# Between two transformer layers: order of the loads, and which engine splits biases and computes norm factors

## The diff under test

SyncE now issues Wk, the context tile, the two biases and Wv, then the first eight tiles of results, then Wq, the other eight tiles, and Wo. Wq and Wo count on the semaphore `in_wq`, and TensorE waits for both (and so for the load of Wo) before the first Q projection. GpSimd, once the stores and the first four loads have landed, splits the biases with the same operations, fills ONE3 and NEG, and releases the V projection. It then computes mean and rstd of each quad with its helper `scale`, nine operations on 100x4 each; VectorE's `variance`, the bias split and its wait for `rstd` leave this stage, and VectorE's `apply` waits for `scaled`. Three pairs of semaphores are merged into one each, with counts that go on from layer 0.

```diff
             sp.wait_ge(sem("tokens_out0"), 16 * NQ)
             expert0(E0 - 1)
 
-            def results_back(l, top, nb):
+            def results_back(l, top, nb, tiles=range(NT)):
 
                 for par in range(2):
                     n = len([i for i in range(nb) if i % 2 == par])
                     sp.wait_ge(sem(f"y_out{l}_{par}"), 16 * n)
                 rows = YS[l][0:NTOK * top].rearrange("(u p) d -> p u d", p=TQ)
                 step = 1 if l == 0 else 2
-                for t in range(0, NT, step):
+                for t in tiles[::step]:
                     if l == 0 and t >= 8:
                         sp.wait_ge(sem("y_used0"), top * ((t - 8) // 2 * 2 + 2))
                     load(results(l, t, step)[0:TQ], rows[:, t * top:(t + step) * top, :], f"y_back_{t // step % 8}")
 
             sp.wait_ge(sem("y_ready0"), NB0)
 
-            for i, n in enumerate(["Wq_w", "Wk_w", "Wv_w", "Wo_w"]):
-                wload([WQ, WK, WV, WO][i], a["L1_xattn_" + n], "in_w4b", KD)
+            wload(WK, a["L1_xattn_Wk_w"], "in_w4b", KD)
+            ctx_tile(0, 0, "in_ct0b")
             load(BC[0], a["L1_xattn_Wv_b"].partition_broadcast(P), "in_w4b")
             load(BC[1], a["L1_xattn_Wo_b"].partition_broadcast(P), "in_w4b")
-            ctx_tile(0, 0, "in_ct0b")
-            results_back(0, TOP0, NB0)
+            wload(WV, a["L1_xattn_Wv_w"], "in_w4b", KD)
+            results_back(0, TOP0, NB0, range(8))
+            wload(WQ, a["L1_xattn_Wq_w"], "in_wq", KD)
+            results_back(0, TOP0, NB0, range(8, NT))
+            wload(WO, a["L1_xattn_Wo_w"], "in_wq", KD)
             ctx_tile(1, 1, "in_ct1b")
             for e in range(PRE1):
                 expert1(e, "in_e0")
...
                 pool.wait_ge(sem("rows_known"), 2 * l + 2)
                 for i in range(nb - 2):
 
-                    pool.wait_ge(sem(f"xt_done{l}"), i + 1)
+                    pool.wait_ge(sem("xt_done"), NB0 * l + i + 1)
                     fetch(i + 2)
                     if i >= lag:
                         store(i - lag)
...
 
             for i in range(2):
                 nc.gpsimd.memset(VP[i], 0.0).then_inc(sem("vp_filled"), 1)
+            for i in range(2):
+                pool.wait_ge(sem(f"y_out0_{i}"), 16 * (NB0 // 2))
+            pool.wait_ge(sem("in_w4b"), 16 * 4)
+            br, w = BVO[0:96], ar(A_BC, 2 * D)[0:96]
+            link(nc.gpsimd.tensor_scalar(ONE3[0:96], CST[0:96, C_PE:C_PE + 1].to_broadcast([96, P]), 0.0, None,
+                                         ALU.is_equal))
+            link(nc.gpsimd.tensor_copy(br, w))
+            link(nc.gpsimd.tensor_tensor(w, w, br, ALU.subtract))
+            link(nc.gpsimd.tensor_copy(br[32:64], w[32:64]))
+            link(nc.gpsimd.tensor_copy(br[64:96], w[64:96]))
+            link(nc.gpsimd.tensor_tensor(w[64:96], w[64:96], br[64:96], ALU.subtract))
+            link(nc.gpsimd.tensor_copy(br[64:96], w[64:96]))
+            nc.gpsimd.tensor_scalar(NEG, IDN, -1.0, None, ALU.mult).then_inc(sem("wo_added1"), 1)
             for q in range(NQ):
-                rstd(11 + q, q * QUAD, QUAD)
+                scale(q, 4 * NT)
 
 
 
...
             pool.wait_ge(sem("tg_ready"), 1)
             for b in range(NT):
                 head_weights(b, b % 2, True, b + 2 < NT, b // QUAD - 1 if b in (4, 8, 12) else None)
-            rstd(11 + NQ, 3 * QUAD, QUAD)
-
-            pool.wait_ge(sem("ln_var"), 12 + NQ)
+            rstd(11, 3 * QUAD, QUAD)
+
+            pool.wait_ge(sem("ln_var"), 12)
             v = MV[0:TQ, 3 * QUAD:NT, 1]
             nc.gpsimd.tensor_tensor(v, v, half, ALU.pow).then_inc(sem("ln_rstd"), 1)
             tile_codes(1, TOP1, NB1)
...
             dve.wait_ge(sem("ln_rstd"), 2)
             apply(3, U, BC[2], BC[3])
 
-            def three_parts(br, w):
-
-                link(nc.vector.tensor_copy(br, w))
-                link(nc.vector.tensor_tensor(w, w, br, ALU.subtract))
-                link(nc.vector.tensor_copy(br[32:64], w[32:64]))
-                link(nc.vector.tensor_copy(br[64:96], w[64:96]))
-                link(nc.vector.tensor_tensor(w[64:96], w[64:96], br[64:96], ALU.subtract))
-                link(nc.vector.tensor_copy(br[64:96], w[64:96]))
-
-
             dve.wait_ge(sem("tg_ready"), 1)
             for q in range(NQ):
                 if q:
...
 
             def norm_between(q):
 
-                dve.wait_ge(sem("bn_done"), 4 * NT + QUAD * (q + 1))
-                variance(q * QUAD, QUAD)
-                if q == 0:
-                    dve.wait_ge(sem("in_w4b"), 16 * 6)
-                    link(nc.vector.tensor_scalar(ONE3[0:96], CST[0:96, C_PE:C_PE + 1].to_broadcast([96, P]), 0.0, None,
-                                                 ALU.is_equal))
-                    three_parts(BVO[0:96], ar(A_BC, 2 * D)[0:96])
-                    link(nc.vector.tensor_scalar(NEG, IDN, -1.0, None, ALU.mult))
-
-                    nc.vector.memset(TMP[:, 0, 0:1], 0.0).then_inc(sem("wo_added1"), 1)
                 if q:
-                    dve.wait_ge(sem("ln_rstd"), 10 + q)
+                    dve.wait_ge(sem("scaled"), 2 * (NQ - 1) + q)
                     apply(q - 1, X)
 
             combine(0, TOP0)
-            dve.wait_ge(sem("ln_rstd"), 10 + NQ)
+            dve.wait_ge(sem("scaled"), 2 * (NQ - 1) + NQ)
             apply(NQ - 1, X)
 
 
...
 
             dve.wait_ge(sem("bn_done"), 6 * NT)
             variance(3 * QUAD, QUAD)
-            dve.wait_ge(sem("ln_rstd"), 11 + NQ)
+            dve.wait_ge(sem("ln_rstd"), 11)
             q3 = slice(3 * QUAD, NT)
             mean, var, rs = MV[0:TQ, q3, 0], MV[0:TQ, q3, 1], RS[0:TQ, q3]
             fa, fc, fd = (ST6[0:TQ, q3, c] for c in (0, 2, 3))
             link(nc.vector.tensor_tensor(var, var, rs, ALU.mult))
             link(nc.vector.tensor_tensor(var, var, rs, ALU.mult))
             nc.vector.tensor_scalar(var, var, EPS, None, ALU.add).then_inc(sem("ln_var"), 1)
-            dve.wait_ge(sem("ln_rstd"), 12 + NQ)
+            dve.wait_ge(sem("ln_rstd"), 12)
             link(nc.vector.tensor_tensor(fa, rs, var, ALU.mult))
             for t in range(3 * QUAD, NT):
                 nc.vector.tensor_scalar(XN[0:TQ, t, :], X[0:TQ, t, :], MV[0:TQ, t, 0:1], ST6[0:TQ, t, 0:1],
...
                     if g == 0:
                         pe.wait_ge(sem(f"k_evac{l}"), 2)
                         pe.wait_ge(sem(f"v_evac{l}"), 3)
+                        pe.wait_ge(sem("in_wq"), 16 * 3)
                     q_proj(l, n, g)
 
                 pe.wait_ge(sem(f"q_evac{l}"), 2 * NQ)
...
             y_proj(0, off, 4, 4096, BR0, 3 * F0, (NB0 - 1) % 2)
 
 
-            pe.wait_ge(sem("in_w4b"), 16 * 6)
+            pe.wait_ge(sem("in_w4b"), 16 * 4)
             pe.wait_ge(sem("in_ct0b"), 16)
             attn_start(1, 3, lambda g: 3 * NQ + 1 + g + 1)
 
...
```

More of the change, by code:

```diff
@@ L707, in xt_evac @@
             def xt_evac(l, i, par):
-                act.wait_ge(sem(f"xt_done{l}"), i + 1)
+                act.wait_ge(sem("xt_done"), NB0 * l + i + 1)
                 if l:
@@ L714, in xt_evac @@
                     ins = nc.scalar.activation(wk(512 + par * D, D), PS[:, 4, 0:D], ACT.Identity)
-                ins.then_inc(sem(f"xt_evac{l}"), 1)
+                ins.then_inc(sem("xt_evac"), 1)
             def y_evac(l, i, par, wait):
@@ L1226, in onehot @@
                 nc.vector.tensor_copy(OHX[0:96, slot, :], OHB[0:96, bass.ds(i, 1)].to_broadcast([96, P])).then_inc(
-                    sem(f"oh_ready{l}"), 1)
+                    sem("oh_ready"), 1)
             def blocks0(i, par, more):
@@ L1780, in x_transpose @@
                     ins = nc.tensor.transpose(PS[:, 4, c * P:(c + 1) * P], wk(par * D + c * P, P), IDN)
-                ins.then_inc(sem(f"xt_done{l}"), 1)
+                ins.then_inc(sem("xt_done"), 1)
             def row(o, n):
@@ L1797, in ab0 @@
                 off = expert_of(i, E0, W0)
-                pe.wait_ge(sem("xt_evac0"), i + 1)
-                pe.wait_ge(sem("oh_ready0"), i + 1)
+                pe.wait_ge(sem("xt_evac"), i + 1)
+                pe.wait_ge(sem("oh_ready"), i + 1)
                 if not first:
@@ L1995, in ab1 @@
                 off = expert_of(i, E1, W1)
-                pe.wait_ge(sem("xt_evac1"), i + 1)
-                pe.wait_ge(sem("oh_ready1"), i + 1)
+                pe.wait_ge(sem("xt_evac"), NB0 + i + 1)
+                pe.wait_ge(sem("oh_ready"), NB0 + i + 1)
                 if not first:
```

## The computation

```python
x = x + tanh(g_xattn[0]) * L0_xattn(_layernorm(x), ctx, ...)
x = x + tanh(g_ffn[0]) * L0_ffn(_layernorm(x), ...)      # 8 experts, top 2
x = x + tanh(g_xattn[1]) * L1_xattn(_layernorm(x), ctx, ctx, ...)
x = x + tanh(g_ffn[1]) * L1_ffn(x, ...)                  # 16 experts, top 4

def _layernorm(x, axis=-1, eps=1e-05):
    m = mean(x); v = var(x)
    return (x - m) / sqrt(v + eps)

def L0_ffn(x):
    topv, topi = top_k(x @ gate_w + gate_b, 2)
    probs = softmax(topv)
    out = sum over e of (probs * (topi == e)).sum(-1)[..., None] * expert(x, e)

def L1_xattn(query, key, value):
    Q, K, V = query @ Wq.T + Wq_b, key @ Wk.T + Wk_b, value @ Wv.T + Wv_b
    attn = softmax(Q K^T / 4, axis=1)       # over the 16 heads
    return (attn @ V) @ Wo.T + Wo_b
```

## Where the time went without the edit

| | |
|---|---|
| time, median of 3 | 1594.48 us (1593.47 to 1598.95) |
| the profiled execution | 1591.27 us, span 1589.5 us |
| PE busy | 1352.3 us (85%) |
| DVE busy | 873.4 us (55%) |
| POOL busy | 545.3 us (34%) |
| ACT busy | 501.6 us (32%) |
| chain that ended last | PE 60%, DVE 27%, issue 5%, DMA 3% |

### Profiler output for the unedited kernel

The page is one execution under the profiler, slowest core; times in us unless marked ns, Lnnn a source line. Parts: engine busy times, 40 slices in busy tenths (PEclk is TensorE's granted clock), DMA queues, the critical chain, the costliest instruction groups (busy, mean ns, idle before and its releaser), DMA issues.

```text
span 1589.5 us, 26382 instructions
## 1 busy us (share of the span) xinstructions
PE 1352.3 (85%) x9414; PEld 838.7 (53%) x9415; DVE 873.4 (55%) x1758; ACT 501.6 (32%) x1075; POOL 545.3 (34%) x528
## 2 busy tenths in 40 slices
PE   6999999999937999999995799898998328999970
PEld 3666666665634555555553455565655314666640
DVE  4566666527571000000004699999999594555536
ACT  2333333322112222222221333343433213444430
POOL 4233130301012111111111166767676324555540
PEclk9999999999958999999997899999998558999995
DMA  9200010030080000000004500000010501222226
GB/s 279 62 20 19 19 28 19 2 104 27 21 288 24 23 23 23 26 20 26 23 17 131 178 20 20 20 20 20 20 31 1 178 2 60 79 76 79 79 80 183
DMA packets 62413, 94.10 MB, mean 59 GB/s; under 512 B 6672, under 2 KB 43352, under 8 KB 62352
## 3 DMA queue, kind: packets, MB, share of 16 engines
q1 hardware_dynamic: 53040, 67.81, 13.6%
q0 software_dynamic: 9312, 25.44, 5.3%
HBM read 75.59 MB, written 17.63 MB: 59 GB/s over the span
## 4 chain that ended last, share of the span: by engine, by line
PE 60%; DVE 27%; issue 5%; DMA 3%; SPq 2%; POOL 1%; ACT 1%; DVEq 0%; POOLq 0%; ACTq 0%
PE PS L1793 7%; PE PS L2002 7%; PE PS L1805 7%; PE PS L1834 7%; DVE head_max L1322 5%; DVE work L1298 4%; PE PS L1521 3%; PE PS L1683 3%; PE PS L1437 3%; PE PS L1448 3%; DVE work L1299 3%; PE PS L1671 2%; PE PS L1582 2%; PE PS L1542 2%; DVE arena L1329 2%
## 5 line engine op out<-in xcount | busy, mean ns | idle before, releaser
L499 POOL TENSOR_TENSOR arena<-arena,head_sum 121x800 f32<-121x800 f32 (+1 forms) x96 | 185.5, 1953 | 121.9 <-DVE head_sum L1306 121.4
L366 POOL DMA_INDIRECT work<-tokens,token_of_row x97 | 94.2, 971 | 273.0 <-PE PS L1780 257.7
L1233 DVE TENSOR_TENSOR work<-work,PS 128x512 f32<-128x512 f32 x32 | 22.0, 688 | 233.4 <-PE PS L1805 233.4
L373 POOL DMA_INDIRECT pairs_y<-work,pair_of_row x97 | 95.7, 987 | 142.9 <-ACT work L721 142.0
L938 DVE TENSOR_REDUCE neg_max<-PS 100x2 f32<-100x722 f32 x128 | 114.7, 907 | 53.7 <-PE PS L1521 52.6
L1793 PE MATMUL PS<-arena,work 128*128 x516 | 130.5, 385 | 0.0
L2002 PE MATMUL PS<-arena,work 128*128 x260 | 123.9, 599 | 0.0
L1805 PE MATMUL PS<-arena,work 128*128 x256 | 121.5, 596 | 0.0
L1834 PE MATMUL PS<-arena,work 128*128 x256 | 115.1, 592 | 0.0
L1437 PE MATMUL PS<-arena 128*128 128x361 f32 x256 | 97.0, 515 | 18.6 <-DMA arena<-in_ctx_t 9.9
L1521 PE MATMUL PS<-arena 32*100 32x361 f32 x512 | 107.6, 499 | 3.5 <-DVE neg_max L938 1.7
(11 more groups left out here) (282 smaller groups left out, 2538.9 us busy)
## 6 DMA issues: line engine op xcount, KB each, us to landing
arena<-in_L_ffn_w SPq DMA_DIRECT2D x40, 512.0 KB, 8.7
arena<-in_ctx_t SPq DMA_DIRECT2D x32, 361.0 KB, 3.0
arena<-in_L_ffn_wg SPq DMA_DIRECT2D x8, 1024.0 KB, 8.1
arena<-pairs_y SPq DMA_DIRECT2D x8, 800.0 KB
arena<-in_L_ffn_w SPq DMA_DIRECT2D x16, 256.0 KB, 8.9
tokens<-arena SPq DMA_DIRECT2D x8, 400.0 KB
work<-pairs_y SPq DMA_DIRECT2D x16, 200.0 KB
arena<-in_L_xattn_w SPq DMA_DIRECT2D x2, 1024.0 KB, 9.7
```

Of the source, the lines that this page charges most:

```text
L373: nc.gpsimd.indirect_dma_start(out=YS[l], out_offset=bass.IndirectOffsetOnAxis(ap=PAIR[:, i:i + 1], axis=0), in_=wk(3584 + (i % 2) * D, D) ...
L499: nc.gpsimd.tensor_tensor(e, e, r.to_broadcast([kn, H, TQ // 2]), ALU.mult).then_inc(sem("p_done1"), 1)
```

## On the chip

Run time stayed within half a per cent, down by 0.43%.

| | before | after |
|---|---|---|
| time, median of 11 runs each | 1591.25 us (1587.11 to 1598.95) | 1584.61 us (1579.59 to 1589.17) |
| ratio after to before | | 0.9957, 95% interval 0.9942 to 0.9973 |
| the profiled execution, its span | 1591.27 us, 1589.5 us | 1579.59 us, 1577.7 us |

What follows compares the result with a forecast made beforehand. The prediction took VectorE's chain ahead of the third quad's transposes as the bound between the layers. VectorE's relief of 8.9 us plus 2.0 for load order minus 0.5 for Wo gave about 10.4 us: 1584 us, range 1579 to 1589.5.

Steps and rivals of the forecast that it cites:

- VectorE's chain sets the end here: Between the layers, each microsecond VectorE saves before the third quad's transposes, which waited 3.50 us, is one of the end.
- The variance: VectorE between the layers: 1.3 us per quad leaves, four times by the third quad's apply, saving 5.1 us.
- a little more: Q projections between the layers: a warmer TensorE could add to the gain; no size given.
- The bias split: VectorE between the layers: splitting the biases leaves it, saving 3.8 us.
- GpSimd's work: Between the layers: bias split of 5 to 6 us, done as first quad's statistics are, and factors; none expected on path.
- The factors of a quad: GpSimd between the layers: about 3.3 us per quad, needed some 5 us on except for the last; off the path.
- The order of the loads: Start of the between-layers stretch: Wq and Wo, 512 KB, go behind; VectorE's first combine gains 2.4 us, counted as 2.0.
- Wo's late landing: Before the first Q projection: Wo landing late gives back 0.5 us.
- the danger that was named: Wo lands among expert weights; Q projections start near 890, attention about 9 us later, 1603 us; chance of slower 0.03.
- The sum: Whole gain between the layers: 8.9 + 2.0 - 0.5, about 10.4 us, giving 1584 us.

## Looking back

### Why the prediction was nearly right in the time, and where its sum was not

**What the change did.** The main cause of the gain is that VectorE no longer computes the mean and variance of the four quads between the layers; GpSimd does, beside the power that it computed already. With only that put back on VectorE the kernel took 0.9983 of the time before (0.9966 to 1.0001), where the whole change takes 0.9957 (0.9942 to 0.9973), and 0.9945 (0.9924 to 0.9966) in a second comparison. The first two intervals overlap a little, but all five comparisons of kernels with this work on GpSimd gave 0.9926 to 0.9957, and the two with it on VectorE (the whole change without this move, and the order of the loads alone) 0.9983 and 0.9996. The profiles show it plainly: with it put back, the stretch from the first weight's load to the first scores was 51.7 us, against 43.4 with the change and 54.9 before, 8.3 of the 11.5 us. Of the 8.3 us, 0.5 are not VectorE's: in that run the stores of the experts' results landed later.

**That VectorE's chain sets the end here.** The forecast took each microsecond that VectorE saves ahead of the third quad's transposes for one of the end. That VectorE sets the pace is right for the kernel before, where these transposes waited 3.50 us for it. In the changed kernel it holds only up to the first quad's apply; from there TensorE runs transposes and Q projections without waiting for VectorE again. The third quad's transposes came 10.0 us sooner behind the first weight's load, and the tail from there to the scores was 1.5 us shorter.

**The variance, forecast at 5.1 us.** Right as far as it went: putting it back delayed the third quad's transposes by 6.05 us, 0.5 of that from later stores. But TensorE's clock came on top. Before, the Q projection behind the wait of 3.50 us took 4.56 us at a mean granted clock of 0.64 of full speed; in the changed kernel there is no such wait, and it took 2.95 us at 1.00. The forecast had named that as "a little more" and put no number on it; with the variance put back the tail grew by 2.2 us.

**The bias split, forecast at 3.8 us.** This term was mis-sized: with the split alone put back on VectorE the stretch was 46.0 us, so the move was worth 2.5 us of it, 0.3 of that from later stores. The forecast took GpSimd's work to be off the path for as long as it ended in time, and it did end in time, 2 us ahead of the first quad's statistics, though it took 6.6 us where 5 to 6 were forecast. But while GpSimd splits the biases, VectorE's first four combines take 3.91 us of busy time; with the split back on VectorE they take 1.75 us and a wait of 0.43. One combine takes up to 1.369 us in the one kernel and never above 0.485 in the other. In the time the 2.5 us do not show: with the split on VectorE the ratio was 0.9948 (0.9927 to 0.9969). The factors of a quad, forecast at 3.3 us on GpSimd, took 4.4 us for the first quad and 3.5 for the last; both stayed off the path, as forecast, the first with 0.2 us to spare (done at 864.5, applied from 864.7), the last behind TensorE's second and third Q projections.

**The order of the loads, forecast at 2.0 us.** The first combine did start 2.1 us sooner behind the first load of results. But with the order of the loads changed alone the time was 0.9996 of before (0.9983 to 1.001). There the third quad's transposes came 1.3 us sooner, and the transposes and Q projection behind them ran at a lower clock (for the projection 0.58 instead of 0.64, 5.01 instead of 4.56 us) and gave back 1.1 us, so that the stretch was 0.2 us shorter. With VectorE's two jobs moved as well, the order was worth 2.2 us of the stretch, about the forecast (45.6 us with everything but the order changed, 43.4 with all). But the time does not show it: with everything but the order changed the ratio was 0.9935 (0.991 to 0.9959), so the order adds nothing to the time that these runs can tell.

**Wo's late landing, forecast at 0.5 us.** The net cost was near that, and the danger that was named, Q projections that start only near 890, did not come: Wo landed 4.7 us after its issue, while loads of the expert weights were still being issued, and the first Q projection started at 869.8. TensorE waited 2.0 us for Wo, yet with Wo loaded earlier the stretch was shorter by 0.2 to 0.4 us only, since a slower first projection (5.10 instead of 4.51 us) and a wait of 0.22 us for VectorE's apply took its place.

**The sum.** The forecast was 10.4 us. The stretch became shorter by 11.5 us and by 11.3 in a second profile, by terms that partly cancelled: the split gave less, the Q projections at the higher clock more, and the loads between nothing and the forecast. In the time only 6.8 us came out (4.3 to 9.2), and 8.8 us (5.4 to 12.1) in the second comparison. That the time of 1584.6 us lies so near the forecast 1584 is partly luck: the forecast started from 1594.48, a median of three runs, and eleven runs of before have the median 1591.25. From there it would have been 1580.9.

**What stays open.** By the profiles, the stretch and attention together fell by 10.2 us, and by 10.0 in the second profile, against measured 6.8 and 8.8 us. The second interval holds its sum and the first just does not; in the five other comparisons the same sum lies within the interval of the time, and no run settles what the first one lacks. Attention took 1.3 us longer than before in both profiles of the changed kernel, with the granted clock at 0.93 in its first 23.3 us and at 1.00 in those of all other kernels. Why the clock falls there was not tried, and that it costs the 1.3 us is not shown, as with Wo loaded earlier attention took 0.9 us longer at a clock of 1.00. The parts ahead of the stretch and behind attention, where all eight profiles do the same work, differ among them by up to 4.4 and 3.7 us, so no single span gives the worth of such a change to a few microseconds.

### What to carry to other kernels

Taking tiny chained operations off the engine that sets the pace pays more than their own time when the engine behind it stops idling: here 5.1 us of operations were worth 8.3 us of the stretch, less 0.5 us for later stores. Work moved to GpSimd is not free for VectorE even when it is off the path in time, so price the VectorE instructions that will run beside it. Loads that land sooner are worth little where the next engine gives the time back, here 0.2 us of the stretch alone and 2.2 us once VectorE was relieved; look for the wait that ends last after the change, not before it.

### What the runs showed of the hardware

VectorE's combine, `scalar_tensor_tensor` with two inputs in SBUF, takes 0.48 us in the later quads and up to 1.369 us beside GpSimd's casts and subtractions of 512 columns (0.61 to 1.20 us each). VectorE's apply, a `tensor_scalar`, takes longer beside GpSimd too: its median is 0.408 us, and 0.605 us at most in the last quad, beside GpSimd's products of 128x200 (no run took these away):

```profile
L901 DVE TENSOR_SCALAR arena<-X,mean_var,rstd x16: 396/408/605, 864.7 to 882.1; 100x256 f32<-100x256 f32 x16
```

The other way round, with the split on VectorE, GpSimd's small additions beside VectorE's subtractions of the split took 0.61 us where they take 0.21 otherwise (GpSimd's timeline of that run):

```profile
859.93 0.61 POOL L439 TENSOR_TENSOR mean_var<-bn_stats 100x4 f32<-100x4 f32 x1
...
868.34 0.21 POOL L439 TENSOR_TENSOR mean_var<-bn_stats 100x4 f32<-100x4 f32 x1
```

The Trainium skill, in the page "SBUF — State Buffer", section "Who interferes with whom", says that a VectorE instruction with two SBUF inputs contends with a GpSimd instruction that reads SBUF, and that which was issued first decides who is blocked. The trace agrees on the first, with 1.369 against 0.485 us for VectorE's combine, and shows both engines as the one that loses, GpSimd with 0.61 against 0.21 us.

TensorE paid for some of its waits twice. Behind a wait of 3.50 us, the third Q projection before ran at a granted clock of 0.64 of full speed, a mean over the two levels of 1.2 and 2.4 GHz, and took 4.56 us; with the change it came without a wait, at 1.00 (2.4 GHz), and took 2.95. The windows view of that projection, before and then after, has the clock third from the end:

```profile
891.74:896.30 4.56, 4.56 (x10) 2.54 (x11) 0.29 (x1) 0.59 (x1) 0.00 (x0) 0.64 0.47 160
```

```profile
880.17:883.12 2.95, 2.95 (x10) 1.73 (x11) 2.18 (x4) 0.59 (x1) 2.34 (x5) 1.00 1.06 373
```

In the two other kernels with such a wait ahead of the third quad (3.50 us with only the loads reordered, 3.28 us with the variance put back) it took 5.01 and 4.61 us. So each of these three waits cost about half its own length once more in the projection behind it. Not every wait did: with the bias split put back on VectorE, the first Q projection came behind 2.38 us of waiting for Wo and took 2.92 us at a clock of 1.00, while in the changed kernel it came behind 2.02 us and took 4.51 us at 0.65. The two differ in what TensorE did before: the transposes ahead of that projection had waited 0.83 us for VectorE in the one and 3.23 us in the other.

```profile
872.16 2.92 PE L1426 MATMUL PS<-arena 128*128 128x400 f32 x8 [2.38 <-DMA arena<-in_L_xattn_Wo_w]
```
